# The output copy beside the eighth expert, whose rows are gathered, summed and scattered straight to the output

## The edit

The first seven experts add to `acc_dram` as before. When the adds of the seventh have landed, `acc_dram` is copied to `out` at once, and at the same time GpSimd gathers the eighth expert's token rows from `acc_dram` into SBUF (`held`; cleared earlier by a memset, since places without a token are skipped by a bounds check). For the eighth expert VectorE computes `y * weight + held` in one instruction, and GpSimd scatters the sums to `out` without an add, after the copy has landed. The codes of the eighth expert get a tile of their own (`cgl`), loaded early; its second big down slot gets a place in another PSUM bank (`ps_y_last`).

```diff
@@ sync engine
+            last = main_rows(E - 1)
+            sp.dma_start(cgl[:, 0:2, :], code_dram[last(0, 2 * P)].rearrange("(m p) c -> p m c", p=P)).then_inc(S["cgl_in"], 16)
+            sp.dma_start(cgl[0:CAP - 2 * P, 2, :], code_dram[last(2 * P, CAP - 2 * P)]).then_inc(S["cgl_in"], 16)
+            for e in range(1, E - 1):
+                load_rows(e + 1, main_rows(e + 1))
                 load_codes(e, main_rows(e))
+            arrive(sp, "added", 48, E - 1)
+            sp.dma_start(out, acc_dram[0:TOK, :]).then_inc(S["out_done"], 16)
...
-            sp.wait_ge(S["added"], 48 * E)
-            sp.dma_start(out, acc_dram[0:TOK, :]).then_inc(S["out_done"], 16)
...
             sp.wait_ge(S["out_done"], 16)
+            sp.wait_ge(S["last_out"], 48)
@@ GpSimd
-            for e in range(E):
+            for e in range(E - 1):
                 arrive(pool, "added", 48, e)
                 add_rows(e)
+                if e == 0:
+                    nc.gpsimd.memset(held, 0.0).then_inc(S["held_clear"], 1)
+            last = E - 1
+            n_most = overflow(pool)
+            pool.wait_ge(S["held_clear"], 1)
+            pool.wait_ge(S["cgl_in"], 32)
+            arrive(pool, "added", 48, last)
+            for m in ORDER:
+                many = SLOTS[m][1]
+                nc.gpsimd.indirect_dma_start(
+                    out=held[0:many, m, :], out_offset=None, in_=acc_dram[0:TOK, :],
+                    in_offset=bass.IndirectOffsetOnAxis(ap=cgl[0:many, m, 0:1], axis=0),
+                    bounds_check=TOK - 1, oob_is_err=False).then_inc(S["held_in"], 16)
+            pool.wait_ge(S["out_done"], 16)
+            for i, m in enumerate(ORDER):
+                many = SLOTS[m][1]
+                arrive(pool, "ys_done", 3, last, i + 1)
+                nc.gpsimd.indirect_dma_start(
+                    out=out, out_offset=bass.IndirectOffsetOnAxis(ap=cgl[0:many, m, 0:1], axis=0),
+                    in_=ys[0:many, m, :], in_offset=None, bounds_check=TOK - 1, oob_is_err=False).then_inc(S["last_out"], 16)
@@ VectorE, eighth expert
+            def move_y_held(n):
+                for i, m in enumerate(ORDER):
+                    many = SLOTS[m][1]
+                    dve.wait_ge(S["held_in"], 48)
+                    arrive(dve, "dn_done", 3, n, i + 1)
+                    weight = cgl[0:many, m, 1:2].bitcast(F32)
+                    for g in range(4 if m == 2 else 1):
+                        cols = slice(g * QL, (g + 1) * QL) if m == 2 else slice(0, L)
+                        y = ps_y_last[m][32 * g:32 * g + 32, 0:QL] if m == 2 else ps_y_last[m]
+                        ins = V.scalar_tensor_tensor(out=ys[0:many, m, cols], in0=y, scalar=weight,
+                                                     in1=held[0:many, m, cols], op0=ALU.mult, op1=ALU.add)
+                    ins.then_inc(S["ys_done"], 1)
@@ TensorE
-            def down(n, w_at):
+            def down(n, w_at, to=ps_y):
...
-                    if m == 1:
+                    if m == 1 and to is ps_y:
                         arrive(pe, "ys_done", 3, n, 1)
...
-                down(e, main_weights(e))
+                down(e, main_weights(e), ps_y if e + 1 < E else ps_y_last)
```

More of the change, by code:

```diff
@@ L153, in build @@
         cg = sb("cg", [P, 3, 2], I32)
+        cgl = sb("cgl", [P, 3, 2], I32)
         most = sb("most", [P, 1], I32)
@@ L162, in build @@
         sil = work_a[:, 2688:2688 + 2 * CAP].rearrange("p (s m) -> p s m", s=2)
+        held = work_a[:, 3264:4032].rearrange("p (m d) -> p m d", m=3)
         hid = work_b[:, 0:FBLOCKS * CAP].rearrange("p (k m) -> p k m", k=FBLOCKS)
@@ L192, in build @@
         ps_y = [ps_x[:, 0, :], ps_qk[:, 1, :], ps_qk[:, 0, :]]
+        ps_y_last = [ps_y[0], ps_st[:, 2, 0:L], ps_y[2]]
         ps_turn = bank[0][:, L:2 * L]
@@ L210, in build @@
                  "rest_turn zero_set rows_clear rest_clear rows_out codes_out total_done most_done tail_zero "
-                 "xg_in cg_in xT_done xTs_done up_done sil_done hid_done dn_done ys_done added").split()
+                 "xg_in cg_in xT_done xTs_done up_done sil_done hid_done dn_done ys_done cgl_in held_clear held_in last_out added").split()
         S = {n: sem(n) for n in names}
@@ L252, in overflow, with rest_rounds @@
             return eng.value_load(most[0:1, 0:1], min_val=0, max_val=TOK)
-        def rest_rounds(eng, serve, first=None, last=None):
-            n = overflow(eng)
+        def rest_rounds(eng, serve, first=None, last=None, known=None):
+            n = overflow(eng) if known is None else known
             with eng.If(n > CAP):
@@ L369, in _ @@
             load_rows(1, main_rows(1))
-            for e in range(1, E):
-                if e + 1 < E:
-                    load_rows(e + 1, main_rows(e + 1))
+            last = main_rows(E - 1)
[3 more added lines that the diff above has]
+                load_rows(e + 1, main_rows(e + 1))
                 load_codes(e, main_rows(e))
+            arrive(sp, "added", 48, E - 1)
+            sp.dma_start(out, acc_dram[0:TOK, :]).then_inc(S["out_done"], 16)
             def serve(p, e):
@@ L383, in prepare_rest, with copy_again @@
                 sp.wait_ge(S["rows_out"], 2 * 16 * TOPK * NT)
-            rest_rounds(sp, serve, prepare_rest, lambda: sp.wait_ge(S["added"], 48 * E * ROUNDS))
-            sp.wait_ge(S["added"], 48 * E)
-            sp.dma_start(out, acc_dram[0:TOK, :]).then_inc(S["out_done"], 16)
+            def copy_again():
+                sp.wait_ge(S["added"], 48 * E * ROUNDS)
+                sp.wait_ge(S["last_out"], 48)
+                sp.dma_start(out, acc_dram[0:TOK, :]).then_inc(S["out_done"], 16)
+                sp.wait_ge(S["out_done"], 32)
+            rest_rounds(sp, serve, prepare_rest, copy_again)
             sp.wait_ge(S["out_done"], 16)
+            sp.wait_ge(S["last_out"], 48)
         @block.gpsimd
@@ L504, in add_rows @@
             def add_rows(n):
-                arrive(pool, "cg_in", 32, n, 32)
+                arrive(pool, "cg_in", 32, n, 32 if isinstance(n, int) else 0)
                 if not isinstance(n, int):
@@ L530, in send_again @@
                     send_rows(t)
-            rest_rounds(pool, serve, send_again)
+                for m in ORDER:
+                    many = SLOTS[m][1]
+                    nc.gpsimd.indirect_dma_start(
+                        out=acc_dram, out_offset=bass.IndirectOffsetOnAxis(ap=cgl[0:many, m, 0:1], axis=0),
+                        in_=ys[0:many, m, :], in_offset=None).then_inc(S["added"], 16)
+            rest_rounds(pool, serve, send_again, known=n_most)
         @block.scalar
@@ L912, in move_y @@
             def move_y(n):
-                arrive(dve, "cg_in", 32, n, 32)
+                arrive(dve, "cg_in", 32, n, 32 if isinstance(n, int) else 0)
                 arrive(dve, "added", 48, n)
@@ L933, in _ @@
                     move_xT(e + 1)
-                move_y(e)
+                    move_y(e)
+            dve.wait_ge(S["cgl_in"], 32)
+            arrive(dve, "added", 48, E - 1)
+            move_y_held(E - 1)
             def serve(p, e):
@@ L1147, in down @@
                     for g in range(4):
-                        ins = mm(ps_y[2][32 * g:32 * g + 32, 0:QL], lhsT=hid[:, k, 2 * P:CAP],
+                        ins = mm(to[2][32 * g:32 * g + 32, 0:QL], lhsT=hid[:, k, 2 * P:CAP],
                                  rhs=w_sb[:, w_at(UPW + k * L + g * QL, QL)],
@@ L1152, in down @@
                 for m in range(2):
-                    if m == 1:
+                    if m == 1 and to is ps_y:
                         arrive(pe, "ys_done", 3, n, 1)
                     for k in range(FBLOCKS):
-                        ins = mm(ps_y[m], lhsT=hid[:, k, m * P:(m + 1) * P], rhs=w_sb[:, w_at(UPW + k * L, L)],
+                        ins = mm(to[m], lhsT=hid[:, k, m * P:(m + 1) * P], rhs=w_sb[:, w_at(UPW + k * L, L)],
                                  start=(k == 0), stop=(k == FBLOCKS - 1))
```

## The computation

```python
B, C, L = 16, 64, 256          # 1024 tokens of 256 features
E, F, TOPK = 8, 704, 2
x = x + tanh(g_xattn) * cross_attention(layernorm(x), ctx)
xt = layernorm(x).reshape(1024, 256)
top_w, top_idx = top_k(xt @ gate_w.T, TOPK);  top_w = softmax(top_w)
combine = zeros(1024, E); combine[token, top_idx] += top_w
y = 0
for e in range(E):
    h = silu(xt @ w1[e].T) * (xt @ w3[e].T)
    y += combine[:, e:e+1] * (h @ w2[e].T)
x = x + tanh(g_ffn) * y
```

## Where the time went without the edit

| what | value |
|---|---|
| time, median of 3 | 366.69 us (365.71 to 367.03) |
| time of the profiled execution | 365.36 us |
| its span | 363.6 us |
| PE busy | 313.7 us (86%) |
| DVE busy | 201.5 us (55%) |
| POOL busy | 106.5 us (29%) |
| granted TensorE clock, mean | 0.938 |

### Its profile

One profiled execution on the slowest core, in us unless ns is written; L12 is line 12 of the kernel. 1 busy time (PEld: TensorE's weight loads), 2 busy tenths in 40 slices (PEclk: granted clock), 3 DMA queues, 4 the chain that ended last, 5 costly groups with the idle time before them and its releaser, 6 DMA issues. The chain is left out here.

```text
span 363.6 us, 6793 instructions
## 1 busy us (share of the span) xinstructions
PE 313.7 (86%) x2428; PEld 250.2 (69%) x2428; DVE 201.5 (55%) x572; ACT 144.7 (40%) x272; POOL 106.5 (29%) x177
## 2 busy tenths in 40 slices
PE   3568999999999999999844079999999999999980
PEld 2357787887778787876623058888888887878760
DVE  3858888888888998888435113232323232323220
ACT  2417777766677577766553001011111111010200
POOL 6010000404025070654764740504041313223131
PEclk9769999999999999999985569999999999999995
DMA  6456757645454355321072310312131313120215
GB/s 211 156 186 206 229 157 231 176 126 162 150 162 145 131 171 162 108 55 35 31 259 75 87 29 23 53 35 32 35 33 34 33 36 33 39 30 5 29 20 137
DMA packets 26008, 36.78 MB, mean 101 GB/s; under 512 B 6880, under 2 KB 21216, under 8 KB 25952
## 3 DMA queue, kind: packets, MB, share of 16 engines
q1 hardware_dynamic: 22000, 31.80, 28.8%
q0 software_dynamic: 3968, 4.48, 7.6%
HBM read 24.18 MB, written 9.00 MB: 91 GB/s over the span
## 5 line engine op out<-in xcount | busy, mean ns | idle before, releaser
L720 DVE TENSOR_REDUCE mraw<-bank 128x2 f32<-128x512 f32 x128 | 84.0, 673 | 7.5 <-PE bank L957 7.0
L957 PE MATMUL bank<-kz,qs 128*128 128x256 f32 x256 | 59.9, 329 | 9.3 <-DMA kz<-ks 6.0
L515 POOL DMA_INDIRECT acc_dram<-work_a,cg x24 | 35.7, 1490 | 105.9 <-DVE work_a L924 71.2
L583 ACT ACTIVATE work_a<-ps_st 128x1024 f32<-128x1024 f32 x64 | 63.0, 1024 | 4.3 <-PE ps_st L966 4.3
L957 PEld LDWEIGHTS bank<-kz,qs 128*128 128x128 f32 x256 | 40.9, 194 | 18.6 <-issue 3.9
L1138 PE MATMUL ps_st<-work_a,w_sb 128*128 128x288 f32 x192 | 51.3, 411 | 0.0
L1138 PE MATMUL bank<-work_a,w_sb 128*128 128x288 f32 x160 | 43.9, 414 | 0.9 <-DVE work_a L901 0.9
L1138 PEld LDWEIGHTS ps_st<-work_a,w_sb 128*128 128x128 f32 x192 | 37.2, 194 | 10.5
L966 PE MATMUL ps_st<-q,kz 128*128 128x256 f32 x256 | 37.8, 290 | 0.0
L973 PE MATMUL ps_x<-work_a,work_b 128*32 128x256 f32 x512 | 37.0, 387 | 0.6 <-issue 0.6
L1138 PEld LDWEIGHTS bank<-work_a,w_sb 128*128 128x128 f32 x160 | 30.9, 194 | 9.3 <-DVE work_a L901 1.2
(11 more groups left out here) (146 smaller groups left out, 450.0 us busy)
## 6 DMA issues: line engine op xcount, KB each, us to landing
w_sb<-in_wts SPq DMA_DIRECT2D x28, 544.0 KB
kz<-ks SPq DMA_DIRECT2D x128, 32.0 KB, 2.1
xs_dram<-zero SPq DMA_DIRECT2D x8, 288.0 KB, 3.3
work_a<-xs_dram SPq DMA_DIRECT2D x8, 288.0 KB, 3.4
w_sb<-in_wts SPq DMA_DIRECT2D x1, 2176.0 KB, 10.0
acc_dram<-x_sb SPq DMA_DIRECT2D x8, 128.0 KB, 3.6
x_sb<-in_xin SPq DMA_DIRECT2D x1, 896.0 KB, 7.5
cx_sb<-in_ctx SPq DMA_DIRECT2D x1, 896.0 KB, 5.8
```

The costliest lines, as they stand in the source:

```text
L515: nc.gpsimd.indirect_dma_start(out=acc_dram, out_offset=bass.IndirectOffsetOnAxis(ap=cg[0:many, m, 0:1], axis=0), in_=ys[0:many, m, :], in ...
L583: nc.scalar.activation(es[:, c % 2, 2 * pair:2 * pair + 2, :, :].rearrange("p h k q -> p (h k q)"), ps_st[:, 2 * pair:2 * pair + 2, :].rea ...
L720: V.tensor_reduce(mraw[:, v % 2, h, :], turn_bank(v, h)[:].rearrange("p (k f) -> p k f", k=2), AX, ALU.max).then_inc(S["max_done"], 1)
L957: ins = mm(turn_bank(v, h)[:, qc * L:(qc + 1) * L], lhsT=qs[:, v % 4, qc * P:(qc + 1) * P], rhs=kz[:, v % 4, h, :], start=True, stop=True)
```

## Timing with the edit

Change in run time: -0.88%.

The changed kernel takes 363.45 us (median of 4, 362.75 to 363.88) against 366.86 us (median of 4, 365.71 to 367.03): the ratio is 0.9912, with a 95% interval from 0.9884 to 0.994. That is 3.4 us less, where 5.7 us less were forecast; the time lies just above the range, whose upper end was 363.2 us.

A forecast was written before the change was run, and what follows sets the result against it. The prediction took a slackless end chain as the bound: last down slot, multiply, add, landing, copy. Without the copy, scatter landing at 357.2 to 357.8 plus 0.4 us gives span 357.6 to 358.2, time 361.0 us, range 359.6 to 363.2.

The forecast's parts named there:

- The copy leaves the chain: End of kernel: the copy, 5.4 us to landing, starts at 340.46 after the seventh expert's adds and lands near 346.
- VectorE's work stays, and the gathers cost nothing: Eighth expert: VectorE's end unmoved, sum one instruction of the same size; three gathers landed near 348, when first needed.
- The scatter leaves when the add did and lands 3.2 to 3.8 us later: Last scatter: goes out near 353.96 like the add before, and lands between 357.2 and 357.8.
- The slower kernel that was feared: GpSimd's gathers and scatters: a bounds check doubles issue to 3.1 us, time about 369 us; chance of slower 0.03.
- With the 0.4 us behind the landing: Kernel's end: 0.4 us follow the scatter's landing, giving a span of 357.6 to 358.2, 5.4 to 6.0 us less.

## Looking back

### Why the prediction was wrong

**The main cause: once the copy is gone from the end, GpSimd's closing DRAIN is there, and it ends 4.7 to 4.9 us after GpSimd's last instruction.** In the changed kernel the last scatter's issue ended at 356.89 us and its data had landed by 358.7; the DRAIN, an instruction that each engine runs where the program is closed, ended at 361.8, and the span at 362.0. The traces side by side, in us (in the last five rows the kernel is altered to test this, and four of them leave parts of the output out or in the wrong rows):

| kernel | VectorE's last end | GpSimd's last end | its DRAIN's end | span | tail behind VectorE |
|---|---|---|---|---|---|
| before | 353.68 | 355.52 | 360.2 | 363.6 | 9.9 |
| changed | 355.10 | 356.89 | 361.8 | 362.0 | 6.9 |
| changed, no overflow branch | 356.82 | 358.61 | 363.5 | 363.7 | 6.9 |
| before, copy alone moved up | 355.37 | 357.21 | 361.9 | 362.1 | 6.7 |
| changed, last slot by a plain DMA | 354.66 | 353.92 | 358.8 | 359.0 | 4.3 |
| changed, all slots by plain DMAs | 356.10 | 347.36 | 352.0 | 360.0 | 3.9 |
| the same, with a late memset on GpSimd | 353.70 | 354.07 | 358.9 | 359.2 | 5.5 |

The DRAIN's end minus GpSimd's last end is 4.7, 4.9, 4.9, 4.7, 4.9, 4.7 and 4.8 us. It doesn't keep a like distance from the landing of the last data: 3.1 us in the changed kernel, 3.4 without the branch, 2.4 with the copy alone moved up (landed at 359.5). The end of the kernel moved with it both ways: a scatter taken from GpSimd brought the DRAIN's end and the span forward, a memset put last on GpSimd, 8.8 us after the issue of its last DMA, pushed them back. What GpSimd does in these 4.7 us no trace shows.

- **The copy leaves the chain: right.** The prediction had it start when the seventh expert's adds had landed. It was issued at 341.81, landed at 347.2, and nothing waited for it. With the copy alone moved up, and the eighth expert's adds left as they were, the kernel took 363.69 us against 366.66 (ratio 0.9901, the full change 0.9912), so this part gives the whole gain to within the spread of the runs.
- **VectorE's work stays, and the gathers cost nothing: right for the stage.** The sum with the held rows took 0.48 us like the multiply, and the small slot started 0.54 us after its matmuls, as before; the last gather had landed 0.9 us earlier.
- **The scatter leaves when the add did and lands 3.2 to 3.8 us later: right in the sum, by luck.** Its issue began 0.80 us after VectorE's end, not 0.28 as the add's before, and it was seen to have landed 2.8 us after that: 3.6 us together, where 3.5 to 4.1 were forecast. Two misses cancel. The slower kernel that was feared, with 3.1 us for each issue with a bounds check, didn't come: an issue took 0.92 to 1.08 us, less than the 1.56 of an add. The Trainium skill, DMA: Bandwidth & Descriptors, section "Anatomy of one DMA — SWDGE (gpsimd) path", puts such a DMA at about 2.0 us plus its bytes at 436 per nanosecond, which gives an estimate of 2.3 us for 128 KB; the trace has 2.8 us from the start of the issue, and the trace decides.
- **"With the 0.4 us behind the landing": this step failed.** The 0.4 us were what stood behind the landing of the copy in the trace before. They were taken for a property of the end, and were only the remainder that the copy left uncovered. Behind the scatter's landing it was 3.3 us, because GpSimd's DRAIN, which the forecast left out, was still to end. The term was 2.9 us too small, and the forecast missed by 2.4 us (361.0 against 363.45). With the eighth expert's rows written by plain DMAs from SP, which lets GpSimd finish early, the tail fell by 3.0 us and the time to 360.91 us. That this is the time forecast is in part chance: the last plain DMA had landed 3.1 us after VectorE's end and not 3.6, and VectorE's own closing DRAIN, 0.5 us later, came last.

The trace before had what was needed. GpSimd's DRAIN ended at 360.2, 3.4 us before the end of the span. As long as GpSimd's last instruction stays where it is, that bounds the gain of taking the copy away: 363.6 minus 360.2, less the 0.2 us that follow the DRAIN in the changed kernel, is 3.2 us. Measured were 3.4 us, with an interval of about 2.2 to 4.3. It fits since the scatter's later issue start and its shorter issue cancel: GpSimd's last instruction ended 1.8 us after VectorE's in both kernels. The chain of waits ends at GpSimd's last DMA and does not list the DRAIN; it stands under the source line that closes the program.

The Trainium skill, VectorE: DVE Perf Modes, section "The DRAIN you can't avoid", tells of a DRAIN from the preamble and postamble, about 12 ns on all five engines. Among the closing DRAINs of the changed kernel SP's, with 7 ns, comes near; those of VectorE (58 ns), ScalarE (67) and TensorE (73) are about five to six times as long, and GpSimd's took 5,632 ns, part of it beside the last scatter's issue. The measurement decides.

### What to carry to other kernels

Before work is taken from the end of a kernel, list for every engine when its last instruction and its closing DRAIN end, and when the last DMA lands; the second latest of these is how far the end can come forward. GpSimd should finish its last instruction some 5 us before the intended end: here a memset of 0.31 us placed last made the tail behind VectorE 1.6 us longer (5.5 against 3.9), and the last indirect DMA moved to another engine's plain DMA made it 2.6 us shorter (4.3 against 6.9). A rest between the last landing and the end of a span is what the covering work left over, not a constant to add to a forecast.

### What the runs showed of the hardware

- GpSimd's closing DRAIN ended 4.7 to 4.9 us after its last instruction in seven traces, behind adds, gathers, scatters and a memset alike, with the overflow branch and without.
- A branch over code that isn't run can cost at the end as well: VectorE's closing DRAIN stood 3.4 to 3.8 us after its last instruction in the six traces with the branch (358.8 against 355.10 in the changed kernel, the branch itself at 355.7), and beside it in the one with the branch left out. On GpSimd the DRAIN began 0.5 us after the branch. In the changed kernel GpSimd covers this; with all slots by plain DMAs it is the last to come.
- An indirect DMA that adds took 1.56 us of issue for 128 rows, a plain scatter or gather of as many rows, with a bounds check, about 1.0 us. But the scatter's issue came 0.80 us after VectorE's instruction that it waited for, also where GpSimd had been idle for only 1.5 us, and the last add of the kernel before 0.28 us after; with the copy alone moved up it was again 0.28 us. The kind of DMA alone doesn't explain this: the small slot's add in the kernel before began 0.86 us after VectorE's instruction (349.96 against 349.10). The cause is open.
